# Six key units ahead of the first sixteen value units of the projection stage, in place of four

## The diff under test

Key units 4 and 5 of the first half move ahead of the sixteen value units of that half; ten key units, no longer twelve, follow them. The value units thus run as units 6 to 21 of the list, where they ran as units 4 to 19. The two tables that tell at which unit token set 1 begins to be loaded and split, and which units must have ended before it is written, go from 20 to 22.

```diff
-UNITS = ([("k", 0, u) for u in range(4)] + [("v", 0, u) for u in range(16)] +
-         [("k", 0, u) for u in range(4, 16)] + [("k", 1, u) for u in range(4)] +
+UNITS = ([("k", 0, u) for u in range(6)] + [("v", 0, u) for u in range(16)] +
+         [("k", 0, u) for u in range(6, 16)] + [("k", 1, u) for u in range(4)] +
          [("v", 1, u) for u in range(16)] + [("k", 1, u) for u in range(4, 16)] +
          [("q", 0, u) for u in range(16)] + [("q", 1, u) for u in range(16)])
...
-SET_FROM = {1: 20, 2: 52, 3: 64}
-SET_FREE = {1: 20, 2: 52, 3: 64}
+SET_FROM = {1: 22, 2: 52, 3: 64}
+SET_FREE = {1: 22, 2: 52, 3: 64}
```

## The computation

```python
q = (hidden_q @ Wq).reshape(b, lq, h, dh)      # hidden_q: layer-normalized x, 2048 x 512
k = (hidden_kv @ Wk).reshape(b, lk, h, dh)     # hidden_kv: ctx, 2048 x 512; weights 512 x 4096
v = (hidden_kv @ Wv).reshape(b, lk, h, dh)
score = jnp.einsum('bqhd,bkhd->bhqk', q, k) * scale + position_bias
...
x = x + jnp.tanh(g_xattn[0]) * _L0_xattn_ref(_layernorm(x, axis=-1), ctx, ...)
x = x + jnp.tanh(g_ffn[0]) * _L0_ffn_ref(_layernorm(x, axis=-1), ...)
```

## Where the time went without the edit

| what | before |
|---|---|
| median of 3 runs | 1893.13 us (1891.23 to 1894.03) |
| profiled execution, time / span | 1891.43 us / 1889.6 us |
| TensorE matmul busy | 1853.8 us, 98% of the span |
| VectorE / ScalarE / GpSimd busy | 58% / 37% / 51% |
| mean granted TensorE clock | 0.994 of full |

### Profiler output for the unedited kernel

One profiled execution on the slowest core, in us unless ns is written; L12 is line 12 of the kernel. 1 busy time (PEld: TensorE's weight loads), 2 busy tenths in 40 slices (PEclk: granted clock), 3 DMA queues, 4 the chain that ended last, 5 costly groups with the idle time before them and its releaser, 6 DMA issues. The chain is left out here.

```text
span 1889.6 us, 37889 instructions
## 1 busy us (share of the span) xinstructions
PE 1853.8 (98%) x15304; PEld 1595.0 (84%) x15304; DVE 1094.8 (58%) x1748; ACT 698.7 (37%) x1773; POOL 958.9 (51%) x762
## 2 busy tenths in 40 slices
PE   8999999999999999999989999999999979999999
PEld 7899988899998888888878888888888768888887
DVE  5334466333345455334357777777778877777673
ACT  4223333332333333333345555555555432222221
POOL 5666688766668788778723332323323442111110
PEclk9999999999999999999999999999999989999999
DMA  5455565644455555467769988799985530000000
GB/s 180 165 179 173 193 204 189 206 156 149 148 190 188 187 181 172 164 220 247 209 214 319 289 272 233 232 330 270 293 258 161 157 98 23 23 23 29 25 16 17
DMA packets 185597, 329.88 MB, mean 175 GB/s; under 512 B 11856, under 2 KB 118480, under 8 KB 176464
## 3 DMA queue, kind: packets, MB, share of 16 engines
q1 hardware_dynamic: 185424, 327.47, 55.3%
HBM read 214.17 MB, written 113.25 MB: 173 GB/s over the span
## 5 line engine op out<-in xcount | busy, mean ns | idle before, releaser
L1411 PE MATMUL bank<-tokens_hi,wkq_hi 128*128 128x512 f32 x888 | 346.9, 391 | 4.6 <-DVE tokens_lo L1014 3.0
L686 POOL TENSOR_TENSOR wkq_lo<-raw_wkq,wkq_hi 128x768 fp32r<-128x768 f32 x126 | 284.3, 2276 | 121.6 <-ACT wkq_hi L792 121.4
L1413 PE MATMUL bank<-tokens_hi,wkq_lo 128*128 128x512 f32 x888 | 345.6, 389 | 0.0
L1412 PE MATMUL bank<-tokens_lo,wkq_hi 128*128 128x512 f32 x888 | 345.6, 389 | 0.0
L1411 PE MATMUL bank<-wv_s_hi,tokens_hi 128*128 128x256 f32 x896 | 255.6, 285 | 3.7 <-POOL wv_s_lo L686 3.7
L1413 PE MATMUL bank<-wv_s_hi,tokens_lo 128*128 128x256 f32 x896 | 254.7, 284 | 0.0
L1412 PE MATMUL bank<-wv_s_lo,tokens_hi 128*128 128x256 f32 x896 | 254.7, 284 | 0.0
L1411 PE MATMUL bank<-wo_hi,attn_t_hi 128*128 128x512 f32 x512 | 206.1, 403 | 2.3 <-DVE attn_t_lo L1191 2.3
L1411 PEld LDWEIGHTS bank<-tokens_hi,wkq_hi 128*128 128x128 f32 x888 | 166.7, 188 | 40.4 <-issue 4.4
L1413 PE MATMUL bank<-wo_hi,attn_t_lo 128*128 128x512 f32 x512 | 200.0, 391 | 0.0
L1412 PE MATMUL bank<-wo_lo,attn_t_hi 128*128 128x512 f32 x512 | 199.5, 390 | 0.0
(11 more groups left out here) (145 smaller groups left out, 3731.9 us busy)
## 6 DMA issues: line engine op xcount, KB each, us to landing
k_t<-c SPq DMA_DIRECT2D x128, 256.0 KB, 2.4
v_by_head<-c SPq DMA_DIRECT2D x128, 256.0 KB, 2.2
q_t<-c SPq DMA_DIRECT2D x128, 256.0 KB, 2.3
kt<-k_t SPq DMA_DIRECT2D x16, 2048.0 KB, 11.0
qt<-q_t SPq DMA_DIRECT2D x16, 2048.0 KB, 15.1
v<-v_by_head SPq DMA_DIRECT2D x64, 512.0 KB, 11.2
raw_wkq<-in_wk SPq DMA_DIRECT2D x32, 512.0 KB, 4.0
raw_wv<-in_wv SPq DMA_DIRECT2D x16, 1024.0 KB, 5.5
```

Of the source, the lines that this page charges most:

```text
L686: pool.tensor_tensor(lo, job_raw(r)[:, a:b, :], hi.bitcast(F32), ALU.subtract)\
L1411: pe.matmul(o, a[0], b[0], start=first_mm, stop=False, skip_group_check=not grouped)
L1412: pe.matmul(o, a[0], b[1], start=False, stop=False, skip_group_check=not grouped)
L1413: return pe.matmul(o, a[1], b[0], start=False, stop=last_mm, skip_group_check=not grouped)
```

## Forecast, written ahead of the run

TensorE, busy for 98% of the span, was taken to bound the kernel. 1893.1 - 3.7 (idle wait) - 2.7 (slow clock) + 1.2 (new waits) = 1887.9 us, range 1885.5 to 1890.2.

## Timing with the edit

Change in run time: -0.23%.

| what | before | after |
|---|---|---|
| median of 10 runs | 1892.47 us (1891.07 to 1895.00) | 1888.21 us (1886.21 to 1891.18) |
| after / before | | 0.9977, 95% interval 0.9969 to 0.9985 |
| profiled execution, time / span | 1891.43 / 1889.6 us | 1887.07 / 1885.3 us |
| mean granted TensorE clock | 0.994 | 0.997 |
| last layer-norm transpose of the projection stage begins | 378.5 us | 373.9 us |

The kernel became 4.3 us faster (0.23%). The last two lines place the gain: the trace after is 4.6 us ahead at unit 35 of the list, where the last layer-norm tile is transposed, and still 4.6 us ahead when the attention stage begins. Nothing is won or lost between.

The account below looks back on a forecast made before the run.

Parts of the forecast that it names:

- The main cause: First value unit: TensorE idles 3.74 us for GpSimd's second low part of the weights; the change removes it, -3.7 us.
- The slow clock: After that idle time, clock 0.50 to about 64 us costs 2.5 to 3 us more; its removal was charged as -2.7 us.
- The new waits: Unit six, around the layer-norm transposes: TensorE idles at full clock as in the second value block, +1.2 us.
- the second block's waits: Second value block: TensorE idles 0.51 us before the transposes and 0.72 us behind them; taken as the pattern.
- The ten key units behind the value block: Ten key units in place of twelve leave slack for the second token set; nothing charged.
- The strongest way to the other side: First value unit: weights as late as before with the same clock fall, only the new 1.2 us left, 1894.3 us.
- The stated slack of two to three units: Behind the value block: slack left for the second token set, whose steps end eight units after they start.

## Afterwards

### Why the prediction was right

**The main cause was named and held.** In the kernel before, TensorE idled 3.74 us in the first value unit because GpSimd delivered the second low part of its weights too late, and then ran at clock 0.50 (1.2 GHz) to about 64 us. The change removes both, and the kernel went from 1892.5 to 1888.2 us. Shown by undoing and redoing it: with the four sums of that job moved to VectorE and no unit moved, the kernel took 1887.7 us, 0.9973 of before; with the wait put back into the changed kernel by a second, superfluous copy of the late subtraction, it took 1893.1 us, 0.9999 of before. The change itself gave 0.9977.

**The slow clock: 2.7 us forecast, 2.6 us measured.** The stage ends 4.6 us earlier in the trace, and 3.74 + 2.6 - 1.72 makes that up. The size is not a constant of the wait, though: with a wait of 3.84 us put back at the same product in the changed kernel, the slow stretch cost only 1.4 us.

**The new waits: 1.2 us forecast, 1.72 us measured, and from another source.** The forecast took them from the second block of value units, where the normalized tile comes late behind GpSimd's value sums, and put them in the sixth unit. The trace has one wait, one unit earlier. The first layer-norm load is now issued at 50.12 us, where before it was at 44.72: it stands behind the first value load of 1 MB, which waits 6.3 us until the fifth key unit's weights are split. It lands 8.7 us after its issue (6.3 us before), VectorE stands 4.07 us for it, and TensorE 1.72 us for VectorE. With the same load issued ahead of the weight loads it landed in 3.6 us and that wait was gone. The Trainium skill, "DMA: Bandwidth & Descriptors", section "Two DMAs through the same engine are not ordered", says that the descriptors within one queue of one engine start in order, though pipelined; the traces agree as far as this one load shows, 8.7 us to landing behind the 1 MB and 3.6 us ahead of it.

The step that failed is taking the second block's waits as all that the first would meet. That block, in the kernel before, has the same two loads 0.4 us apart, and VectorE stands for the tile there too (SPq issues the loads, DVE is VectorE):

```profile
357.89 0.33 SPq L449 DMA_DIRECT2D raw_wv<-in_wv  x1
358.27 0.43 SPq L578 DMA_DIRECT2D ln_x<-in_x  x1
...
365.09 0.69 DVE L1021 BATCH_NORM_STATS2 ln_stats<-ln_x 128x6 f32<-128x512 f32 x1 [1.73 <-DMA ln_x<-in_x]
```

TensorE does not wait for those 1.73 us. In the first block the tile lands 1.9 us later after its issue (8.7 against 6.8 us) and is issued 0.5 us later against VectorE's work, so that VectorE stands 4.07 us, more than TensorE can spare. Why it lands later there no run shows.

The forecast waits were real and only hidden: with that load issued early the 1.72 us wait went, and 0.44 + 0.79 = 1.23 us appeared where the forecast had put them, so the kernel stayed at 1888.0 us. That the wait which did come is only 0.5 us larger than the forecast ones is chance.

**The ten key units behind the value block cost nothing, as forecast.** TensorE shows no wait for token set 1. The stated slack of two to three units was not looked into further, as no wait depends on it.

**The strongest way to the other side did not come.** It needed the value weights to be late again by as much. The second low part now ended 0.9 us ahead of its product.

The sum was 1893.1 - 3.7 - 2.7 + 1.2 = 1887.9 us, a fall of 5.2 us; by the trace the fall is 3.74 + 2.6 - 1.72 = 4.6 us, and the medians differ by 4.3 us.

### What to carry to other kernels

When an engine of 98% busy share has a single wait of some microseconds, price the slow clock behind it too: here the idle time was 3.74 us and the whole cost 6.3 us, though with the wait put back into the changed kernel the slow clock cost about half as much. A wait at the start of a stage can be cured by more work ahead of it or by moving the late work to another engine, and both gave the same here; the first needs no new code, but it moves the other loads of that time: the first layer-norm load went out 5.4 us later. Before a new wait is charged or cured, look at what it hides: a wait of 1.72 us stood ahead of 1.23 us of others, so that by the trace taking it away was worth 0.5 us, and the runs show no gain.

### What the runs showed of the hardware

The granted clock did not follow the length of the wait alone. Behind 1.72 us of idle time, after the change, it stayed at 1.00. Behind 1.90 us, with five key units ahead, it fell to 0.50 about 1.3 us after TensorE had resumed (0.70 over the slice from 66 to 68 us is 1.2 us at 0.50), was up again at 70.2 us, and cost 1.4 us. Behind 3.84 us, with the wait put back, it fell 1.4 us after TensorE had resumed, from 82.4 to 85.8 us, and cost 1.4 us. In the kernel before it fell at 57.0 us, within the 3.74 us of idle time and 0.8 us before TensorE resumed, was up again at 63.8 us, and cost 2.6 us. So what the clock cost went with the length of the slow stretch. This is TensorE in the kernel before at the fall (stretch, length, busy, records, granted clock, DMA share, GB/s):

```profile
56.50:57.00 0.50, 0.00 (x0) 1.00 1.02 381
57.00:57.50 0.50, 0.00 (x0) 0.50 0.50 184
```

Why it fell early and long in one execution and late and short in others is not shown; each of these is a single trace.

The start of the kernel shows the same. TensorE waits there, behind its first matmuls, for the first tokens' low part, and the wait differs between executions. 3.17 us of idle time after the change left the clock at 1.00, as did 2.99 us before; 2.82 us with the first layer-norm load issued early, and 2.47 us with the wait put back, went with a fall to 0.50; the moved load and the second subtraction come only after 40 us. With the load issued early the clock was 0.68 between 10 and 20 us, with 30 records where the trace after has 42, and the later units there run some 2.8 us late (VectorE's sum L1060 at 52.72 us against L1058 at 49.97 us after the change). These are the product behind the wait after the change, then the same product and TensorE's window with the load issued early.

```profile
10.46 0.47 PE L1411 MATMUL bank<-tokens_hi,wkq_hi 128*128 128x512 f32 x1 [3.17 <-DVE tokens_lo L1014]
...
10.35 0.77 PE L1413 MATMUL bank<-tokens_hi,wkq_hi 128*128 128x512 f32 x1 [2.82 <-DVE tokens_lo L1016]
...
10.00:20.00 10.00, 9.65 (x30) 0.68 0.35 117
```

Positions in traces of two kernels are thus compared from a common unit on, and times by the runs.
